# Second experts: a token's two halves are added into a buffer of their own, and the next token's loads wait for that addition

**Trace summary.** How to read it: one execution, slowest core, us unless ns; L and a number is a source line. 1 busy time by engine, 2 the same in 40 slices (tenths; PEclk the granted TensorE clock), 3 DMA queues, 4 the chain that set the end, 5 groups by cost and what they waited for, 6 DMA issues and landing times. The chain is left out here.

```text
span 1911.3 us, 35511 instructions
## 1 busy us (share of the span) xinstructions
PE 1579.4 (83%) x9290; PEld 1194.0 (62%) x9290; DVE 1077.5 (56%) x3471; ACT 859.5 (45%) x2040; POOL 1040.8 (54%) x1023
## 2 busy tenths in 40 slices
PE   7988996889768999998898988441379999999982
PEld 3466664656446777676676666321379988888871
DVE  4122334777721244676858567776345577777764
ACT  3421222323124556775675857641145544555541
POOL 6040003677774333335766767667776666666652
PEclk9999997999888999999999999765689999999996
DMA  8936554996448586767785655597466688888884
GB/s 300 277 81 184 144 131 147 344 366 259 155 161 315 200 304 246 255 219 250 275 303 198 217 175 184 189 402 263 162 195 202 189 279 290 290 274 280 283 266 169
DMA packets 246482, 450.23 MB, mean 236 GB/s; under 512 B 92976, under 2 KB 175072, under 8 KB 243680
## 3 DMA queue, kind: packets, MB, share of 16 engines
q1 hardware_dynamic: 170736, 243.03, 40.0%
q0 software_dynamic: 47856, 147.81, 20.9%
q10 hardware_dynamic: 27712, 57.28, 9.1%
HBM read 282.46 MB, written 241.80 MB: 274 GB/s over the span
## 5 line engine op out<-in xcount | busy, mean ns | idle before, releaser
L918 POOL DMA_INDIRECT y_b<-h_y,h_ix x314 | 315.9, 1006 | 165.7 <-issue 114.7
L918 POOL DMA_INDIRECT y_a<-h_y,h_ix x208 | 210.0, 1010 | 229.6 <-ACT h_y L1574 187.9
L884 POOL DMA_INDIRECT xs_b<-h_x,slot_of x256 | 257.9, 1007 | 117.8 <-issue 77.2
L1251 PE MATMUL ps<-w_all,h_pair 128*128 x832 | 288.1, 470 | 0.0
L1169 PE MATMUL ps<-w_all,h_xT 128*128 x1280 | 264.5, 329 | 0.2
L884 POOL DMA_INDIRECT xs_a<-h_x,slot_of x192 | 192.9, 1005 | 114.2 <-issue 57.6
L1261 PE MATMUL ps<-w_all,h_pair 89*128 (+1 forms) x832 | 222.8, 390 | 29.4 <-ACT h_y L1574 29.4
L1261 PEld LDWEIGHTS ps<-w_all,h_pair 89*128 89x128 f32 (+1 forms) x832 | 159.9, 195 | 95.5 <-issue 46.4
L1518 ACT COPY h_xT<-ps 128x256 f32<-128x256 f32 x320 | 119.1, 372 | 212.6 <-PE ps L1162 212.6
L1169 PEld LDWEIGHTS ps<-w_all,h_xT 128*128 128x128 f32 x1280 | 201.4, 191 | 3.1 <-issue 2.6
L1186 PE MATMUL ps<-w_all,h_hT 96*128 x640 | 194.7, 385 | 4.0 <-issue 1.6
(11 more groups left out here) (280 smaller groups left out, 2758.5 us busy)
## 6 DMA issues: line engine op xcount, KB each, us to landing
xs_b<-void_d SPq DMA_DIRECT2D x40, 1128.0 KB, 8.2
h_x<-xs_b SPq DMA_DIRECT2D x80, 564.0 KB, 5.5
h_c<-y_a ACTq DMA_DIRECT2D x28, 768.0 KB
xs_a<-void_d ACTq DMA_DIRECT2D x16, 1128.0 KB, 14.2
w_all<-in_exp SPq DMA_DIRECT2D x6, 2560.0 KB, 22.0
h_e<-xs_a SPq DMA_DIRECT2D x26, 564.0 KB, 4.8
h_x<-xs_a SPq DMA_DIRECT2D x26, 564.0 KB, 4.7
h_x<-y_b SPq DMA_DIRECT2D x28, 512.0 KB
```

Source lines behind the costliest of these rows:

```text
L884: pool.indirect_dma_start(xs_d[L.name], bass.IndirectOffsetOnAxis(ap=slot_of[:, g * GT + j, k:k + 1], axis=0), h_x[:, g % q["slots"], j, : ...
L918: pool.indirect_dma_start(y_d[L.name], bass.IndirectOffsetOnAxis(ap=h_l[L.name]["ix"][:, i % IX:i % IX + 1], axis=0), result_buffer(L, i), ...
L1251: m = pe.matmul(out_, h_pair[:, i % 2, c * P:(c + 1) * P], w_all0[:, bass.ds(e * L0.W + c * 2 * L0.H, 2 * L0.H)], start=False, stop=(c == ...
```

**Timings so far.**

| what | value |
|---|---|
| time, median of 3 runs | 1914.76 us (1909.45 to 1922.37) |
| time of the profiled execution | 1913.07 us |
| span in its profile | 1911.3 us |
| TensorE matmul busy | 1579.4 us (83%) |
| VectorE busy | 1077.5 us (56%) |
| ScalarE busy | 859.5 us (45%) |
| GpSimd busy | 1040.8 us (54%) |
| DMA moved | 450.23 MB, mean 236 GB/s |

**Computes.**

```python
routing_weights, selected_experts = lax.top_k(probs, K)          # K = 8 of E = 64
combine = jnp.zeros((T, E)).at[jnp.arange(T)[:, None], selected_experts].add(routing_weights)
def body(acc, ws):
    wgu, wd, we = ws
    gate, up = jnp.split(x @ wgu, 2, axis=-1)
    out = (jax.nn.silu(gate) * up) @ wd
    return (acc + we[:, None] * out, None)
...
x = x + jnp.tanh(g_ffn[1]) * _L1_ffn_ref(_layernorm(x, axis=-1), ...)
```

**Patch.** The addition of the two halves writes to a new buffer `s_s` and signals `s_read`; the last two parts work on `s_s`. The loads of the next token's two halves wait for `s_read` instead of for the end of the addition. The load of its residual and the store of the token before are taken out into `token_rest`, which runs one batch later and still waits for `s_done`. In the last stage the loads of the residuals `c_x` are issued before the wait for the last results, those of `c_a` after it.

```diff
+                s_s = s1("s_s", [P, 2 * D])
...
+        s_read, s_read0 = wk_less, UNITS
...
             def token_in(t):
                 if t % GT == 0:
                     results_landed(sp, L1, tiles_of_groups(L1, t // GT + 1))
                 if t:
-                    sp.wait_ge(s_done, t)
+                    sp.wait_ge(s_read, s_read0 + t)
                 of = of_tokens(L1)[t // GT, :, t % GT, :]
                 for h in range(2):
                     sp.dma_start(halves[h], ...).then_inc(s_in[h], 16)
+
+            def token_rest(t):
+                if t:
+                    sp.wait_ge(s_done, t)
                 if t >= 2:
                     sp.wait_ge(out_st, 16 * (t - 1))
                 sp.dma_start(s_x[:, t % 2], x_d[:, t * D:(t + 1) * D]).then_inc(sx_in, 16)
                 if t:
                     token_out(t - 1)
...
                     for t in load_at.get(m, []):
                         token_in(t)
+                    for t in load_at.get(m - 1, []):
+                        token_rest(t)
...
-            results_landed(sp, L1)
             sp.wait_ge(s_done, NT - GT)
             token_out(NT - GT - 1)
             for j in range(GT):
                 t = NT - GT + j
                 sp.dma_start(c_x[:, j], x_d[:, t * D:(t + 1) * D]).then_inc(c_in[j], 16)
+            results_landed(sp, L1)
+            for j in range(GT):
                 sp.dma_start(c_a[:, j], of_tokens(L1)[NG - 1, :, j, :]).then_inc(c_in[j], 16)
...
                     elif part == 2:
                         dve.drain()
-                        dve.tensor_tensor(halves[0][:, 0:2 * D], halves[0][:, 0:2 * D], halves[1][:, 0:2 * D], ALU.add)
+                        dve.tensor_tensor(s_s[:], halves[0][:, 0:2 * D], halves[1][:, 0:2 * D], ALU.add).then_inc(s_read, 1)
                     elif part == 3:
                         dve.drain()
-                        dve.tensor_tensor(halves[0][:, 0:D], halves[0][:, 0:D], halves[0][:, D:2 * D], ALU.add)
+                        dve.tensor_tensor(s_s[:, 0:D], s_s[:, 0:D], s_s[:, D:2 * D], ALU.add)
                     else:
                         dve.wait_ge(sx_in, 16 * t + 16)
                         dve.drain()
-                        dve.scalar_tensor_tensor(x_t, halves[0][:, 0:D], gate, x_t, ALU.mult, ALU.add)\
+                        dve.scalar_tensor_tensor(x_t, s_s[:, 0:D], gate, x_t, ALU.mult, ALU.add)\
                            .then_inc(s_done, 1)
```

More of the change, by code:

```diff
@@ L732, in slots @@
                 sp.wait_ge(need_ready, 1 if L is L0 else 2)
-                for m in range(-(-(MIX_STEPS + 1) // HB) + nb - 1 if L is L0 else max(n, max(load_at) + 1)):
+                for m in range(-(-(MIX_STEPS + 1) // HB) + nb - 1 if L is L0 else max(n, max(load_at) + 2)):
                     if (EARLY if L is L0 else 0) <= m < n:
```

**Outcome.** Run time went down by 0.79%.

The changed kernel takes 1899.24 us (median of 5 runs, 1896.84 to 1904.28) against 1917.87 us for the kernel before in the same comparison: 18.6 us less, a ratio of 0.9921 with a 95% interval of 0.9899 to 0.9944. The gain is real and under 1%. The profiled execution has a span of 1897.5 us.

The account below looks back on a forecast made before the run. It took a ring, SyncE's wait for the last addition step before the next token's loads, as the bound: about 34 us freed, two fifths taken back by longer landings, 20 gained, plus 1 in the last stage; 1915 - 21, about 1894 us, range 1877 to 1910.

Parts of the forecast that it names:

- a ring of additions and loads: Second experts' stage: SyncE waits 149.4 us for the last addition step before next token's loads; a token costs 1.2 us extra.
- One source for both waits: Second experts' stage: SyncE's wait delays halves and rows, making VectorE wait 13.9 and 4.8 us, TensorE 20.2 us.
- the rows that go ahead of the remaining wait: SyncE's program, second experts' stage: one batch load goes ahead of the remaining wait; no separate gain given.
- longer landings on a DMA at 0.96: Second experts' stage: DMA busy share rises from 0.87 to 0.96, longer landings take back about two fifths, leaving 20 us gained.
- The ceiling: Second experts' stage: the most the change frees is 28 times 1.2 us, about 34 us.
- The last stage: End of kernel: moving the last four loads ahead of the wait for the last stores saves another 1 us.
- The way to the slower side: DMA engines are the real limit; earlier loads crowd rows and result stores: 1922 us; slower by over 1% had 0.05.

Follow-up runs that it names:

- the fastest kernel tried: Changed kernel with residual first, two more tiles of room, and each group's first-token wait and loads moved behind the next rows: 1888.24 us, ratio 0.9839 to kernel before.

**Why the prediction was right in size and wrong in one step.**

In this stage SyncE issues, in the order of one program, the tiles' rows for TensorE and, for each of 28 tokens (blocks of 128), two halves of its results and its residual, which VectorE adds up. "Intervals" are the times from one token's addition to the next. The prediction had 21 us less, 1894 us; 18.6 less were measured, 1899.2 us.

The main cause: the kernel before issued the loads of the next token's halves only at the end of the addition before, and that held up the second experts' tiles. With that one wait put back, in a kernel that has the rest of the change and loads a token's residual ahead of the next token's halves, the time went from 1893.0 to 1907.2 us. With the early loads alone, and the residual loaded right behind the halves as before, the kernel took 1897.8 us, as little as with the whole change (1899.2); there the rest of the change gained 4.3 us at the ordinary intervals and lost 5.8 at the last three.

- **That a ring of additions and loads bounds this stage was right.** The halves go out 2.8 us earlier, where the prediction said about 3. SyncE's wait ahead of the halves went from 149.4 to 87.0 us, TensorE's wait for rows from 20.2 to 2.3 us, and the first and last addition are 15.1 us closer together.
- **One source for both waits was right in part.** The prediction let SyncE's one wait delay the halves and the rows behind them. With the rows put first and the halves still issued only at the end of the addition, TensorE's wait turned into VectorE's (48.1 us for the first halves instead of 13.9) and the kernel was slower than before, 1946.3 us. So putting the rows first was no cure. But with the rows right behind the late halves, and the residual and the store behind the rows, TensorE's wait for rows was 5.1 us and VectorE's for the first halves 22.5: much of TensorE's wait hung on what stood between the halves and the rows, not on SyncE's wait alone.
- **It gave the two parts of the change one price.** It named the rows that go ahead of the remaining wait, but no worth of their own. Moving the residual's load and the output store behind the next rows was worth 12 us with the late wait still there (the last stage's new order included). The two parts overlap: together they gave 25.7 us, the early loads alone 20.9.
- **The step that failed: longer landings on a DMA at 0.96 "take back about two fifths".** In the changed kernel the landings hardly got longer: the second halves landed in a median of 6.1 us before and 6.4 after, the first ones in 4.9 and 4.8 (from each issue to the last update of its semaphore in the trace, where a few updates are missing). In the fastest kernel tried the second halves took 7.5 us, with the DMA engines at 0.93, and even so ordinary tokens came every 11.34 us, where TensorE's pace is 11.28: issued 2.6 us before the addition before them ended, the loads were early enough. What was missing went elsewhere, to two waits of SyncE's program. That the sum came near all the same is luck in part: a ceiling that was too low met a loss that was put down to the wrong cause.
- **First of these: a group's first token.** Tokens come in groups of four, and the first one's loads wait until the group's results are stored, and no part of the change touches that: the six intervals took 81.6 us before and 82.5 after, where TensorE needs 67.7. With the residual loaded first, two more tiles of room (between those results and their addition) only turned VectorE's wait into TensorE's, since the next rows stood behind the same wait (1897.3 us); with that wait moved behind the rows as well, the time was 1888.2 us.
- **Second: a wait that the change made.** In the last group, tokens come every six tiles, and there the split put the 26th token's residual behind the 27th token's loads; VectorE stood 5.3 us and TensorE 4.5. With the order of the two swapped the kernel took 1893.0 us, 6.2 less.
- **The ceiling was mis-sized.** The prediction took 34 us, 28 times 1.2, with TensorE's pace at 11.25 us for every interval; there are 27, and the last three are six tiles long and could have come to 8.46 each. Against 296.1 us at TensorE's pace the kernel before was 41 us over. 15 were gained; of the 26 left, 14.8 lie at the groups' first tokens, 7.7 at the last three and 3.1 at the ordinary ones.
- **The last stage.** The step from the last stored result to the loads became 0.9 us shorter, 1 us expected; from the last addition to the end it was 43.5 us before and 43.0 after. No run has this part alone.
- **The chances.** Faster by over 1% had the larger chance, 0.58; the gain was 0.8%, within the 1% that had 0.37, and with the residual's order mended it was 1.4%. The way to the slower side, rows and stores crowded out by earlier loads, did not show: the rows came sooner.

That SyncE's wait holds whatever stands behind it is seen in the batches of rows, which are issued only after the token loads are let go: at 1580.3 us behind halves at 1577.6 in the kernel with two more tiles of room. The Trainium skill says where such a wait stands, in "DMA: Bandwidth & Descriptors", section "Anatomy of one DMA — SWDGE (gpsimd) path": DMA engines do not wait on semaphores, the wait is the issuing sequencer's. The traces agree as to the issuing side, with 149.4 us of SyncE's waits ahead of these loads before and 87.0 after; what the DMA engines themselves wait for, no run here shows.

**What to carry to other kernels.**

An engine that issues several streams from one program in order lets its longest wait delay all of them: for each wait, list what stands behind it, and put ahead of it what is ready sooner. Free a buffer at its last read, not at the end of the work that began with it. After such a change read the places where the rhythm differs (the first of a group, the shorter steps at the end), since a new order that is free in the steady rhythm can stall there.

**What was not expected of the hardware.**

A stall of TensorE of a few microseconds can cost more than itself. The changed kernel around the fifth token, by stretches of 5 us (length; busy us and count of TensorE, its weight loads, VectorE, ScalarE and GpSimd; TensorE's granted clock, DMA share, GB/s):

```profile
1570.00:1575.00 5.00, 5.00 (x35) 4.69 (x34) 3.76 (x14) 2.80 (x11) 3.89 (x4) 1.00 0.31 110
1575.00:1580.00 5.00, 3.87 (x24) 3.18 (x22) 1.30 (x5) 2.27 (x9) 3.89 (x4) 1.00 0.81 229
1580.00:1585.00 5.00, 3.98 (x15) 3.27 (x16) 3.82 (x11) 1.22 (x5) 1.88 (x2) 0.73 1.04 374
1585.00:1590.00 5.00, 5.00 (x20) 4.38 (x20) 2.71 (x9) 1.61 (x7) 2.55 (x4) 0.59 0.94 293
1590.00:1595.00 5.00, 5.00 (x34) 4.62 (x33) 3.69 (x12) 2.70 (x11) 3.24 (x4) 1.00 0.82 274
```

TensorE was busy 3.87 and 3.98 of 5 us, and then its granted clock was 0.73 and 0.59 in the mean of two stretches, that is, partly at 1.2 GHz instead of 2.4: from 1585 to 1590 it was busy throughout and did 20 matmuls where 34 go at full clock, by estimate 14 / 34 x 5 = 2.1 us lost in that stretch alone. It fell again after the wait for the residual, through which TensorE stood 4.5 us. In the trace of the kernel before the clock is 1.00 from 1400 to 1880 us, although TensorE idled more in sum (18.4 us between 1500 and 1850, against 11.9). Nor is it the length of one gap alone: the longest before the first fall is 1.8 us, and the kernel before has one of 2.2 us (at 1684.3) with no fall after it. Which stalls the clock follows is not shown. The Trainium skill, "TensorE: Matmul & The Clock Gate", section "Part 1: The HAM clock gate", has the two levels and says that "the default state is throttled, and activity releases the throttle"; these rows agree, with 0.59 while TensorE was busy throughout and 1.00 in the stretch after.
